# Prototype attention by batch in fours of tiles, self keys of heads 8 to 15 by transfers, and query heads 4 to 15 picked in the lead of the long attentions

## The diff under test

Prototype attention and the projection ahead of it become one stage. The context comes a second time from memory with tokens on the partitions, as the right side of the weighting; the weighted means of the context are multiplied by Wv at the end, by batch. Two tiles share a bank, one bias product and one exponential, and four tiles make a group.

In `project_heads` the self keys of heads 8 to 15 are written by transfers instead of picks, with their two further copies made by transfers at the start of the attention. Ahead of a cross or top attention only query heads 0 to 3 are picked; heads 4 to 15 are picked in the attention's lead in place of idle products, and copied by ScalarE. For that the rows of the projected heads are reordered (`BY_GROUP` in place of `BY_DIM`) in the weights, biases, tables and selection matrices. The diff is cut to its core:

```diff
@@ -405,6 +408,8 @@
                 sp.dma_start(x[:, :], x_in[bass.ds(pair, 1), :, :].rearrange("a p n -> (a p) n")).then_inc(loaded, 16)
                 sp.dma_start(ctx[:, :, :].rearrange("p b n -> p (b n)"),
                              ctx_in[bass.ds(pair, 1), :, :].rearrange("a p n -> (a p) n")).then_inc(ctx_loaded, 16)
+                sp.dma_start(v0.rearrange("p t d -> p (t d)"),
+                             tokens_in[bass.ds(pair, 1), :, :].rearrange("a p n -> (a p) n")).then_inc(tokens_loaded, 16)
...
-        picks = [(q_stack, q_parts, q_jobs, h) for h in range(HEADS)]
+        picks = [(q_stack, q_parts, q_jobs, h) for h in range(HEADS if tokens_only else GROUP)]
         if tokens_only:
-            picks += [(k_tokens, self_k, jobs, h) for h in range(HEADS)]
+            picks += [(k_tokens, self_k, jobs, h) for h in range(HEADS // 2)]
...
-                if not tokens_only:
+                if tokens_only:
+                    sp.wait_ge(lo_done, jobs)
+                    for g in range(GROUPS // 2, GROUPS):
+                        for i in range(3):
+                            sp.dma_start(k_tokens[8 * i:8 * i + 8, GROUP * g:GROUP * g + GROUP, :],
+                                         self_k[32 * g:32 * g + 32, i, :]).then_inc(self_terms, 16)
+                else:
...
+                if not tokens_only:
+                    idle_products(pe, 22, pick_banks[0])
+                elif rope:
+                    idle_products(pe, 12, 6)
                     pe.wait_ge(turned, 2 * jobs)
-                if rope or not tokens_only:
-                    idle_products(pe, 12, pick_banks[0])
...
         spare_from = min(n for n in range(steps + 1) if first_chunk[n] == all_chunks)
+        picked_after = {c: GROUP + i for i, c in enumerate(c for c in range(chunks) if c % 4 < 3)} if cross else {}
...
+                else:
+                    late = k_tokens[:, HEADS // 2:HEADS, :]
+                    sp.wait_ge(self_terms, 96)
+                    for j in (1, 2):
+                        sp.dma_start(late[PART_ROWS * j:PART_ROWS * j + 24, :, :], late[0:24, :, :]).then_inc(self_copies, 16)
...
                     if cross and c == 0:
                         pe.wait_ge(k_copies[u % 4], 32 * (u // 4 + 1))
+                        if 1 <= u < GROUPS:
+                            pe.wait_ge(picks_copied, GROUP * u)
+                    if not cross and u == 2 and c == 0:
+                        pe.wait_ge(self_copies, 32)
...
+                def pick(h):
+                    i = h - GROUP
+                    if i >= 2:
+                        pe.wait_ge(picks_copied, i - 1)
+                    for j in range(3):
+                        mm = pe.matmul(ps[PART_ROWS * j:PART_ROWS * (j + 1), 4 + i % 2, :], select[:, h, :],
+                                       q_parts[:, j, :], start=True, stop=True)
+                    mm.then_inc(picked, 1)
                 for c in range(lead):
                     phase_a(c)
-                    idle_products(pe, 2 if cross else 1, 6)
+                    if c in picked_after:
+                        pick(picked_after[c])
+                    else:
+                        idle_products(pe, 2 if cross else 1, 6)
                     if c >= chunks and c % chunks == min(1, chunks - 1):
                         turn_maxima(c // chunks - 1)
+                if picked_after:
+                    pe.wait_ge(picks_copied, len(picked_after))
...
+                for i in range(len(picked_after)):
+                    act.wait_ge(picked, i + 1)
+                    act.copy(q_stack[0:SCORE_ROWS, GROUP + i, :], ps[0:SCORE_ROWS, 4 + i % 2, :]).then_inc(picks_copied, 1)
...
                 for c in range(lead):
                     phase_a(c)
-                    idle_products(pe, 3, 6)
+                    if c % 2 == 0 and c // 2 < HEADS - GROUP:
+                        pick(GROUP + c // 2)
+                    else:
+                        idle_products(pe, 3, 6)
                     if c >= quarters and c % quarters == 6:
                         turn_bounds(c // quarters - 1)
+                pe.wait_ge(picks_copied, HEADS - GROUP)
...
-    def project_prototypes():
-        q_job, qk_job = 0, 5
-        jobs = [([(ctx[:, b, t * P:t * P + tile_rows(t)], w("0v"))], v0[0:tile_rows(t), b * CTX_TILES + t, 0:D])
-                for b in range(PAIR) for t in range(CTX_TILES)]
-        jobs.insert(q_job, ([(w("0q"), normed[:, :])], tmp_a[:, :]))
-        jobs.insert(qk_job, ([(w("0kT"), tmp_a[:, :])], tmp_b[:, :]))
+    def prototype_attention():
...
+                def queries():
+                    for b in range(PAIR):
+                        pe.matmul(ps[:, 4 + b, 0:TOK], w("0q"), normed[:, cols[b]], start=True, stop=True) \
+                            .then_inc(q_ready, 1)
+                    idle_products(pe, 2, 3)
+                    for b in range(PAIR):
+                        pe.wait_ge(q_copied, b + 1)
+                        pe.matmul(ps[:, 6 + b, 0:TOK], w("0kT"), tmp_a[:, cols[b]], start=True, stop=True) \
+                            .then_inc(qk_ready, 1)
+                    idle_products(pe, 2, 3)
+                def phase_a(n):
+                    b, r = n // 4, n % 4
+                    qt, half = r // 2, r % 2
+                    bank = 2 * (n % 2)
+                    if r == 0:
+                        pe.wait_ge(qk_copied, b + 1)
+                    if n >= 2:
+                        pe.wait_ge(max_done, n - 1)
+                    for col in range(0, HALF - half, 512):
+                        width = min(512, HALF - half - col)
+                        mm = pe.matmul(ps[:, bank + col // 512, 0:width],
+                                       tmp_b[:, b * TOK + qt * P:b * TOK + (qt + 1) * P],
+                                       ctx[:, b, half * HALF + col:half * HALF + col + width], start=True, stop=True)
+                    mm.then_inc(a_ready, 1)
+                def turn_maxima(b):
+                    pe.wait_ge(neg_ready, b + 1)
+                    for i in range(2):
+                        mm = pe.transpose(ps[0:3, 4 + 2 * b, i * P // 2:(i + 1) * P // 2].bitcast(BF16),
+                                          parts[:, 2 * b + i, :], ident16[:, :])
+                    mm.then_inc(neg_turned, 1)
+                def scores_t(group):
+                    for p in group:
+                        if p < 4:
+                            pe.wait_ge(max_done, 7 + p // 2)
+                        else:
+                            pe.wait_ge(exp_done, p - 3)
+                        if p == 0 or p == seam:
+                            pe.wait_ge(row_ready, 1 + p // seam)
+                        if p == seam:
+                            row = neg_row0[:, :].rearrange("p (b n) -> p b n", b=PAIR)
+                        else:
+                            row = neg_row0[:, cols[int(p > seam)]].unsqueeze(1).to_broadcast([3, 2, TOK])
+                        pe.matmul(ps[:, p % 4, :], ones16[:, :], row, start=True, stop=False, skip_group_check=True)
+                    for p in group:
+                        for n in (2 * p, 2 * p + 1):
+                            b, t = n // tiles, n % tiles
+                            mm = pe.matmul(scores_of(n), ctx[:, b, t * P:t * P + tile_rows(t)], tmp_b[:, cols[b]],
+                                           start=False, stop=n % 2 == 1, skip_group_check=True)
+                        mm.then_inc(st_ready, 1)
+                def weighted(group):
+                    for p in group:
+                        pe.wait_ge(exp_done, p + 1)
+                        for n in (2 * p, 2 * p + 1):
+                            b, t = n // tiles, n % tiles
+                            e = probs_of(n)
+                            for qt in range(2):
+                                mm = pe.matmul(ps[:, 4 + 2 * b + qt, 0:D + 1], e[:, qt * P:(qt + 1) * P],
+                                               v0[0:tile_rows(t), n, :], start=(t == 0), stop=(t == tiles - 1))
+                        mm.then_inc(pv_done, 1)
...
                 pe.wait_ge(weights_loaded, 16)
+                queries()
                 pe.wait_ge(ctx_loaded, 16)
...
+                for n in range(4 * PAIR):
+                    phase_a(n)
+                    if n == 5:
+                        turn_maxima(0)
+                pe.wait_ge(ones_set, 1)
+                for g in range(len(groups) + 1):
+                    if g < len(groups):
+                        scores_t(groups[g])
+                    if g == 1:
+                        turn_maxima(1)
+                    if g == seam // 2 + 2:
+                        turn_means(0)
+                    if g >= 1:
+                        weighted(groups[g - 1])
+                    if g == seam // 2 + 3:
+                        values_of_means(0)
+                idle_products(pe, 3, 4)
+                turn_means(1)
+                idle_products(pe, 2, 4)
```

(166 more changed lines are left out.)

48 lines of the change are left out of this document (19 added, 29 removed).

## What the kernel has to compute

```python
# layer 0, prototype attention: one head of width 128
attn0 = softmax((ln(x) @ Wq) @ (ctx @ Wk).T / sqrt(128)) @ (ctx @ Wv)
# layers 1 to 3: 16 heads of width 8
x = x + self_attention(norm(x))            # layer 3: in windows of 64 tokens
x = x + cross_attention(norm(x), ctx)      # layer 3: softmax over the 16 largest scores of a query
x = x + feed_forward(norm(x))
```

## The kernel as it stood

| what | value |
|---|---|
| median of 3 runs | 2356.93 us (2353.64 to 2359.74) |
| profiled execution | 2350.97 us, its span 2348.7 us |
| TensorE busy, share of the span | 2102.7 us, 90% |
| VectorE busy | 1575.8 us, 67% |
| ScalarE busy | 1308.0 us, 56% |
| GpSimd busy | 137.2 us, 6% |
| TensorE clock granted, mean | 0.957 of full |

### One profiled run, no edit

How to read it: one execution, slowest core, us unless ns; L and a number is a source line. 1 busy time by engine, 2 the same in 40 slices (tenths; PEclk the granted TensorE clock), 3 DMA queues, 4 the chain that set the end, 5 groups by cost and what they waited for, 6 DMA issues and landing times. The chain is left out here.

```text
span 2348.7 us, 42241 instructions
## 1 busy us (share of the span) xinstructions
PE 2102.7 (90%) x15756; PEld 981.8 (42%) x15810; DVE 1575.8 (67%) x4767; ACT 1308.0 (56%) x2668; POOL 137.2 (6%) x131
## 2 busy tenths in 40 slices
PE   7988999889999898888879889998899998988887
PEld 5543444443444443333345434444434444433333
DVE  5265884557772569999533668746587724799995
ACT  1344577353776526788413436763547665177774
POOL 1002000030000100000000120000300002000000
PEclk9999999999999899999899999999999998999889
DMA  3002220002200020110010031100032000101100
GB/s 159 1 1 46 41 43 2 29 18 48 49 18 1 10 40 14 23 30 17 2 39 0 2 64 33 33 2 29 17 52 45 17 1 18 32 17 28 24 16 7
DMA packets 14340, 62.81 MB, mean 27 GB/s; under 512 B 5664, under 2 KB 5792, under 8 KB 11040
## 3 DMA queue, kind: packets, MB, share of 16 engines
q1 hardware_dynamic: 14112, 59.86, 11.9%
HBM read 14.47 MB, written 0.52 MB: 6 GB/s over the span
## 5 line engine op out<-in xcount | busy, mean ns | idle before, releaser
L1020 DVE TENSOR_REDUCE maxima<-ps 128x1 f32<-128x801 f32 (+3 forms) x656 | 579.6, 920 | 137.6 <-PE ps L871 96.4
L1152 ACT ACTIVATE shared<-ps 128x512 f32<-128x512 f32 (+1 forms) x960 | 521.3, 597 | 206.5 <-PE ps L918 204.8
L1380 DVE MAX8 ctx<-ps 128x8 f32<-128x100 f32 (+1 forms) x2048 | 381.6, 253 | 28.4 <-PE ps L1273 27.0
L310 PE MATMUL ps<-ident 128*128 128x512 bf16 x1060 | 299.7, 395 | 16.2 <-issue 8.7
L1508 ACT ACTIVATE shared<-ps 128x512 f32<-128x512 f32 (+1 forms) x416 | 247.5, 601 | 67.3 <-PE ps L1309 48.8
L937 PE MATMUL ps<-shared,values 128*32 128x256 f32 (+1 forms) x3328 | 267.7, 394 | 0.0
L918 PE MATMUL ps<-q_stack,k_room 99*128 99x256 bf16 (+1 forms) x1504 | 236.5, 278 | 3.2 <-ACT shared L1152 1.3
L1495 ACT ACTIVATE shared<-ps 128x512 bf16<-128x512 f32 (+1 forms) x344 | 205.9, 599 | 36.4 <-PE ps L1300 36.3
L1273 PE MATMUL ps<-k_room,q_stack 96*128 96x400 bf16 (+1 forms) x512 | 167.4, 352 | 50.1 <-DVE ctx L1380 49.5
L871 PE MATMUL ps<-k_room,q_stack 96*128 96x512 bf16 (+2 forms) x768 | 189.5, 335 | 5.6 <-DVE maxima L1020 2.7
L918 PEld LDWEIGHTS ps<-q_stack,k_room 99*128 99x128 bf16 (+1 forms) x1504 | 111.2, 99 | 179.0 <-ACT shared L1152 113.8
(11 more groups left out here) (255 smaller groups left out, 2660.5 us busy)
## 6 DMA issues: line engine op xcount, KB each, us to landing
k_room<-k_room SPq DMA_DIRECT2D x80, 300.2 KB
k_room<-k_parts SPq DMA_DIRECT2D x120, 100.1 KB
weights<-in_weights SPq DMA_DIRECT2D x1, 5187.0 KB, 17.5
shared<-shared SPq DMA_DIRECT2D x16, 300.2 KB
ctx<-in_ctx SPq DMA_DIRECT2D x2, 1601.0 KB, 6.9
shared<-in_rope SPq DMA_DIRECT2D x2, 1601.0 KB, 6.8
q_stack<-neg_rows SPq DMA_DIRECT2D x192, 3.0 KB
shared<-k_parts SPq DMA_DIRECT2D x24, 100.1 KB
```

What stands on the lines that cost most here:

```text
L310: pe.matmul(ps[:, bank, :], ident16[:, :], ident16[:, :].unsqueeze(1).to_broadcast([P, 4, P]), start=True, stop=True)
L1020: dve.tensor_reduce(dst, src, AX.X, ALU.max).then_inc(max_done, 1)
L1152: e = act.activation(probs[n % 4][0:rows, 2 * hp:2 * hp + 2, :], src, ACT.Exp, scale=SCALE)
L1380: m = dve.max(candidates[:, u % 2, r, at:at + 8], ps[:, n % 3, k:QUARTERS[quarter][1]:pieces])
```

## A guess before measuring

TensorE was taken as 90% busy, so the change counts where it shortens stages run one after another: prototype 20, key picks 26 and query picks 18 make 64 us, 2357 to 2293 us, range 2268 to 2325.

## Timing with the edit

Run time went down by 4.1%.

The changed kernel takes 2260.01 us (median of 4 runs, 2255.57 to 2261.73) against 2357.05 us in the same comparison: a ratio of 0.9586, 95% interval 0.9567 to 0.9605. The profiled execution took 2261.73 us, its span 2260.0 us. The spans of the two profiles differ by only 88.7 us: the profiled run before, 2350.97 us, lies 6.1 us under the median of its kernel, and the one after 1.7 us over.

The account below looks back on a forecast made before the run.

Parts of the forecast that it names:

- prototype term: Prototype attention with its projection, both pairs: 12 us off the tiles, 9 us net from the value projection, together about 20 us.
- The value projection: Prototype stage: its 104 products, 13.3 us over both pairs, go; 9 us net of the serial tail for Wv.
- A key pick: Projections ahead of self attentions: 96 picks took 63.7 us of TensorE; half go, 32 us.
- A query pick: Projections ahead of long attentions: 0.34 us each by VectorE's pace; 72 of 96 move into leads, 24.6 us.
- the price of a prototype tile: Prototype tile loop: 1.28 us falls to 1.05 us as products stop waiting on ScalarE; 52 tiles give 12 us.
- the products with Wv at the end: End of the prototype stage: Wv on the means adds a serial tail, estimated at 2 us a pair.
- the amounts given back: Deductions for possible waits: 6 us off the key picks, and query picks counted at 18 us instead of 24.6.
- the key picks: Self keys: 32 us saved less 6 us, as the window attention's third unit waits early for copies; 26 us.
- the query picks: Long attentions: 24.6 us moved into leads, counted as 18 us since transfers and GpSimd's clearing may end those stages.
- the longer run of idle products: Projections ahead of long attentions: it covers a wait for the key and query split that stands anyway.

## Review

### Why the forecast was too small

The forecast was 2293 us, 64 us less; measured were 2260 us, 97 us less.

**The main cause of the outcome** is that work left stages in which nothing overlaps the next, and the time went with it almost undiminished: 26.4 us in the prototype stages and 3.4 us in the expert stage behind them, 34.4 us in the projections ahead of the self attentions, 22.0 us in those ahead of the cross and top attentions, 86 of the 88.7 us by which the two profiled spans differ. Each part put back alone cost its share: with the old prototype stages the kernel took 2293.3 us, with all self key heads picked 2296.2, with all query heads picked in the projection 2288.0, where the changed kernel's ratio to the kernel before means 2257.5 us. By their ratios that is 34, 39 and 31 us, 104 in sum, which is the 97 us within what the intervals leave.

**The step that failed** is the size of the terms of the sum, 24.7 us too small by the stages. The forecast held 12.6 us back for waits of which 3.8 us came; its prototype term, 20 us, left out a serial chain of 5.2 us and the clock, 1.5 us; the expert stage, put at nothing, gave 3.4 us; and the order of two lines, also put at nothing, gave about 3 us.

**Right: the direction, the places, and most prices.** The value projection was put at 6.65 us a pair, and its stretch shrank from 9.05 to 2.66 us. A key pick was put at 63.7 us over 96, 0.66 us, and eight fewer shortened the window attention's projection by 5.22 us. A query pick was put at 0.34 us, and twelve fewer shortened a cross attention's projection by 3.99 us. The price of a key pick, nine products of 379 ns each in 0.66 us, goes with three products of 32 output columns running side by side: in the leads three of them together take 0.40 us. The Trainium skill ("TensorEngine Tiling (Array Packing)", Tiling Modes) has 128 by 32 as four tiles that work independently; the trace agrees for the three that are used here, by that 0.40 us.

**Right by luck: the price of a prototype tile.** A tile was to fall from 1.28 to 1.05 us because TensorE would no longer wait on ScalarE inside it, and four tiles took 4.19 us. But TensorE did not wait there: it was counted busy for all 32.22 us of the old tile loop, and the exponential, 0.38 us, waited 0.90 us for TensorE. What got shorter are TensorE's own products: bias 0.21 to 0.13 us a tile, scores 0.53 to 0.45, weighting 0.54 to 0.47. Tiles and end of the stage gave 3.4 us a pair, where the forecast had 6 us less 2 us for the products with Wv at the end.

**Wrong: the amounts given back.** The forecast took 6 us off the key picks for waits on transfers (of the keys of heads 8 to 15, first needed by an attention's third unit), and 6.6 us off the query picks for stages that might end on transfers or on GpSimd's clearing; no row stood behind either. The first came to 0.60 and 0.62 us, in the window attentions only: the other self attentions have eight rounds of scores and maxima ahead of that unit, and none of them waited for the copies. Of the second, 2.6 us is missing (22.0 of 24.6), and for another reason. GpSimd's clearing (5.48 us) fits into a projection of 8.9 us. But the longer run of idle products, which was to cover a wait that stands anyway, outlasts that wait in the two projections ahead of top attentions: the picks started 1.46 us after the query split was done, when the 22 idle products ended, where they had started 0.06 us after it. So some 9 of the 12.6 us that were held back were never paid.

**Missed: a chain that the batches now hide.** The prototype term priced projection and tiles, not the stretch between them. TensorE used to wait 2.10 us for the maxima of both batches to be split; now the first batch's row is made while the second batch's maxima run, and the stretch went from 14.02 to 11.43 us, 5.2 us for two pairs.

**Missed: two lines in another order.** In the rotary projections, 12 idle products used to stand between the end of the rotation and the first pick; they now stand ahead of the wait. With only that order put back, the second of these stages took 24.00 instead of 22.33 us; with all picks and the new order they took 27.68 and 27.72 us, where the kernel before had 29.16 and 29.19 us at the same clock. That is why these stages gained 6.7 and 6.9 us where eight picks alone are 5.2.

**Missed: the clock.** Before, the expert stage ran at a granted clock of 0.92 in both pairs and took 21.56 us; after, 19.86 us at 1.00, in both pairs, 3.4 us. The first pair's tile loop before also had a clock of 0.95, about 1.5 us. With the old prototype stages put back, the dips came back (0.94 and 0.92 in those stages, 0.92 in one expert stage). So they go with the old stage, which is shown; not with its waits at the end alone, since without the new stage's idle products there TensorE was busy for 1.16 of 3.44 us, and the clock stayed at 1.00. What else differs in the rows is the stretch of the maxima, in which TensorE was busy for 11.41 of 14.02 us before and for 11.42 of 11.43 us after; in all three old tile loops with a dip it begins about 1 us behind that stretch. No run put that stretch back alone, so it is not shown to be the cause. The clock also took something back: in the first cross attention, 3.9 us.

**Open:** 97 us by medians against 88.7 us by the profiles. The profiled run before took 2350.97 us, under all four timed ones (2353.64 to 2359.74), and the profiled run after, 2261.73 us, was the longest of its four. Runs of one kernel differ by several us with their mean clock, and in which stages the unprofiled runs differ is not known.

### What to carry to other kernels

Where stages meet at barriers and one engine is busy all through them, work taken out of a stage comes off the end in full: sum it over all the places where the stage runs, and take a deduction only for a wait whose length a row shows. Idle products belong ahead of a wait and must end before it does: behind it twelve of them cost 1.5 us a stage here, and 22 ahead of one outlasted it by 1.46 us. Time for work in a lead that another engine paces costs nothing as long as the slot stays shorter than that engine's step (0.90 us here with or without it). When a two-batch stage is split by batch, price also the serial chain between its phases, and look at the stage behind it for the clock. And where a price comes out right, check its reason too: the tile's 1.05 us had another one than the forecast gave.

### What the runs showed of the hardware that was not expected

The lower clock level came back with a stage's structure from run to run, but not always at the same place: in the old prototype stage and the stage behind it each of four passes lost time to it (1.7 to 4.7 us), sometimes in the tile loop, where a tile took 2.33 instead of 1.28 us, sometimes in the next stage. In the new one none of ten passes did, with or without the idle products at its end. And a transfer of 1677 KB, issued right behind one of 1601 KB, needed 11.2 us to land against 6.8 us for the first; in both pairs that was still ahead of the first maximum.
